# Causal masks added through 32x32 array tiles, and the first slots of a cross attention run beside the last slots of the attention before it

## The chip, the cores and the metric

The kernel runs on one core of one Trainium2 chip. The metric is the device time of one launch in microseconds (us), the median of several runs. The engines are TensorE (PE, its weight loads PEld), VectorE (DVE), ScalarE (ACT), GpSimd (POOL) and SyncE (SP, which issues the DMAs). They run side by side and meet only at semaphores; each of them takes its own instructions strictly in the order written.

## The reference, cut to what matters

Six layers change `x` of shape (B=16, T=128, D=128) one after the other. The change touches the first two and the fourth, all with H=16 heads of 8 channels:

```python
x = x + L0_attn(layernorm(x))        # first attention: causal mask, softmax over corr * fitness
x = x + L0_xattn(layernorm(x), ctx)  # cross attention: rotary q and k, no mask
x = x + L0_ffn(layernorm(x))         # hidden layer: one scale over the whole tensor
x = x + L1_attn(layernorm(x))        # causal attention
x = x + L1_xattn(ctx, layernorm(x))  # latent attention
x = x + L1_ffn(x)
# causal attention, per batch element and head
scores = jnp.where(kpos <= qpos, q @ k.T * scale, finfo.min)
out = softmax(scores) @ v
```

The first attention masks its correlations likewise (`corr * m`, then -1e10 where `m` is 0).

## The kernel before, in words

Each stage is one Python function per engine (`first_attention`, `cross_attention`, `hidden_layer`, `causal_attention`, `latent_attention`), written by hand as a software pipeline. A loop over slots `u` emits, for each engine, the steps of several batch elements at different depths. A slot handles one half (8 heads) of one batch element; there are NU = 32 halves. `Until.wait_ge` puts a semaphore wait in front of the next instruction. Nothing but these waits and the written order decides what runs when.

**PSUM.** `sA` and `sB` are two banks each and single buffered: scores and transposed scores of one half. `OB` holds the values product and the denominators, `M[0..2]` everything small.

**A pair.** `a_pair` (first attention) and `pair` (cross and causal attention) write the scores of one half into `sA` and the transposed scores of another into `sB`, with stationary operands of 32 rows. In the trace this is four matmuls `sA<-zz`, `sB<-zz` that start within 0.02 us, twice (an f32 matmul is two instructions). Where the stage has a causal mask, a matmul `put(halfA[k], identb, mask)` goes ahead: a bf16 identity of 128x128 against a mask of 128x512, one for each bank. That is two in a slot of the first attention (`hide`, on `sA` alone) and four in a slot of the causal attention (`causal_q` on `sA`, `causal_k` on `sB`). The cross attention has none.

**First attention, slot u.** PE: masks and `a_pair` (waits `a_bz` from POOL, `a_T` from ACT, `a_W` from DVE), then in even slots `a_front`, `a_rows`, `dens`, `a_values`, in odd slots `a_sums`, `values`, and the output projection into `M[2]`. ACT: Tanh out of `sA`, Exp into `probs`. DVE: the product `a_W` (L1273) that frees `sB`, `quotient` (L1242, L1244), `normed` (L1157), `residual` (L1250). POOL: `affine_select` on `probs` (L988), the padded operands `zz` (L982, L995), `rstd` (L950, L954).

**Cross and causal attention, slot u.** PE: masks (causal only), `pair`, `shift` (subtracts the maxima in `sB`), `pv` (values and denominators of a whole element, even slots) or the projections of the next element (odd slots), and last `turn_max`. DVE: `maxima` (L1298, L1305, L1306) out of `sA`, then `turn_max` on PE turns them, ACT copies them (L773) and takes Exp out of `sB` (L781). POOL: `masked` makes `qkz` (L1012).

The PE loop of the first attention runs `u` from -8 to NU + 7, its last halves at depth; only after its end comes the cross attention's loop from -5 to NU + 3. The same holds on the other engines, with POOL clearing one third of `hT` (`p.memset`, L1017) between them.

```python
for u in range(-8, NU + 8):      # PE, first_attention
    a_pair(u)
...
for u in range(-5, NU + 4):      # PE, cross_attention
    pair("x", u, False, (("a_T", NU), ("a_W", NU)))
```

Of the kernel before, what the change touches and what calls it, by code (L numbers as in the profile page):

```python
# [14 lines left out]
H, HD = 16, 8  # L15
# [21 lines left out]
WIDE = ["identb", "hide", "causal_q", "causal_k", "sel", "sel2"]  # L37


def decoder(nc, x, ctx_in, mask, mask_t, sq_a, sq_x, sq_d, rows_a, rows_d, cols, ident_in, head_in, rope_in,  # L40
            wide_in, identb_in, w_gate, w_up, w_down, l_wq, l_wkv, l_wo, f1_w, out):
    stack = ExitStack()
    with stack:
# [43 lines left out]
        wide_sb = sb("wide_sb", [128, 5, 512], bf16)  # L87
        hide, causal_q, causal_k = (wide_sb[:, i, :] for i in range(3))
        sel = wide_sb[:, 3, :].rearrange("p (i k) -> p i k", i=GH)
        sel2 = wide_sb[:, 4, :].rearrange("p (i k) -> p i k", i=GH)  # L90
# [36 lines left out]
        n2, rlen, nt1, nt2 = (sb(n, [128, B * H]) for n in ("n2", "rlen", "nt1", "nt2"))  # L127
# [16 lines left out]
        vz = many(3, "vz", [128, G, 160])  # L144
# [27 lines left out]
        lqT = [flat_p[2][:, i * 512:(i + 1) * 512].rearrange("p (j t) -> p j t", j=4) for i in range(2)]  # L172
        sqr = [flat_p[0][:, i * 512:(i + 1) * 512] for i in range(2)]
# [17 lines left out]
        bias_row = sb("bias_row", [1, B, T], bf16)  # L191
# [21 lines left out]
        def heads(t):  # L213
            return t.rearrange("p (g i e) -> p g i e", g=G, e=HD)

# [49 lines left out]
        def _(pe):  # L265
# [5 lines left out]

            def prologue():
# [77 lines left out]
            def values(ph, c):  # L350
                for i in range(GH):
                    for g in range(G):
                        put(OB[rows32(g), 0:T], vz[c % 3][:, g, 32 * i:32 * i + 32], probs[c % 3][:, GH * g + i, :],
                            start=i == 0, stop=i == GH - 1)

            def dens(ph, c):
                for i in range(GH):
                    for g in range(G):
                        last = put(OB[rows32(g), T:2 * T], izero[:, 32 * i:32 * i + 32], probs[c % 3][:, GH * g + i, :],
                                   start=i == 0, stop=i == GH - 1)  # L360
                last.then_inc(s_(ph + "_pv"), 1)

            def first_attention():
# [3 lines left out]
                for u in range(-8, NU + 8):  # L367
# [10 lines left out]
                    else:  # L378
# [11 lines left out]
                        if 0 <= c < B:  # L390
                            pe_until.wait_ge("a_oT", c + 1)
                            pe_until.wait_ge("a_vz", min(c + 4, B))
                            put(M[2][:, D:2 * D], oT[c % 2][:, :], SQ["a0_o"]).then_inc(s_("a_wo"), 1)
                    if u == -4:
                        weights()


            def pair(ph, u, causal, before):
                us, on_s, on_t = u + 1, 0 <= u + 1 < NU, 0 <= u < NU
                if on_s:  # L400
# [4 lines left out]
                    if causal:  # L405
                        for k in range(2):
                            put(halfA[k], identb[:, :], causal_q, stop=False)
                if on_t:
# [3 lines left out]
                    if causal:  # L412
                        for k in range(2):
                            put(halfB[k], identb[:, :], causal_k, stop=False)
# [36 lines left out]
            def cross_attention():  # L451
                pe.wait_ge(s_("in_c"), IN_C)
                for u in range(-5, NU + 4):
                    pair("x", u, False, (("a_T", NU), ("a_W", NU)))
                    if 0 <= u < NU:
                        shift("x", u)
                    if u % 2 == 0:
                        c = (u - 2) // 2
                        if 0 <= c < B:
                            if c == 0:  # L460
                                pe_until.wait_ge("a_oT", B)
                            pv("x", c)
                    else:
                        f = (u + 5) // 2
                        if 0 <= f < B:
                            if f == 0:
                                pe_until.wait_ge("a_abT", B)
                            pe_until.wait_ge("a_xn", f + 1)
                            pe_until.wait_ge("x_vz", f - 1)
                            pe_until.wait_ge("x_xcT", f)  # L470
                            transpose(M[0][:, 0:T], xn_all[:, f, :], ident[:, :])
                            transpose(M[0][:, T:2 * T], ctx[:, f, :], ident[:, :]).then_inc(s_("x_T"), 1)
                        f = (u + 3) // 2
                        if 0 <= f < B:
                            pe_until.wait_ge("x_xcT", f + 1)
                            pe_until.wait_ge("x_rope", f)
                            if f == 0:
                                pe_until.wait_ge("a_den", B)
                            for i, (w, s) in enumerate((("x0_q", 0), ("x0_qswap", 0), ("x0_k", 1), ("x0_kswap", 1))):
                                last = put(M[1][:, i * T:(i + 1) * T], SQ[w], xcT[f % 2][:, s, :])  # L480
                            last.then_inc(s_("x_qk"), 1)
                        c = (u - 3) // 2
# [1064 lines left out]
```

## Time and profile before

| | us |
|---|---|
| median of 3 runs | 878.55 (878.38 to 878.92) |
| the profiled execution's own time | 879.52 |
| its span in the profile | 877.8 |
| PE busy / DVE busy / ACT busy / POOL busy | 724.8 / 612.9 / 375.2 / 366.9 |
| first attention, even stretch | 66 to 170 |
| transition | 170 to 220 |
| cross attention, even stretch | 220 to 310 |
| its end and the hidden layer | 310 to 372 |
| causal attention: start, even stretch, end | 372 to 392, to 504, to 528 |
| latent attention and last layer | 528 to 878 |

A row of the timeline is: start in us, duration in us, engine, line, operation, output<-input, shapes, count, and in square brackets the engine's idle time ahead of it with what ended it. The granted clock of TensorE is given as a share of 2.4 GHz: 1.00 is that level, 0.50 is 1.2 GHz, values between are a mean over a stretch. All matmuls go through one helper, so their line is L270; they are told apart by their operands. `big` is the buffer behind `tt` and `hT`, `wide_sb,identb` are the masks.

### The profile page before, as it was taken

To read this page: it belongs to the slowest core of one execution; us is meant where nothing else is said; L and a number is where in the kernel's file an instruction comes from. 1 tells how busy PE (TensorE), PEld (TensorE's weight loads), DVE (VectorE), ACT (ScalarE), POOL (GpSimd) and SP (SyncE) were. 2 spreads that over 40 slices of the span, in tenths; PEclk is the share of its full clock that TensorE was granted. 3 is DMA by queue.
4 is the path that set the end of the run, shared out by engine and by line. 5 is a ranking of instruction groups with operands and counts; after the bars stand their busy time and mean duration, and the time that the engine had idled before them with its cause. 6 is when DMAs were issued, how large, how long until landed. Compare 5 with 4: busy or idle time off the path is not lost.

```text
span 877.8 us, 20108 instructions
## 1 busy us (share of the span) xinstructions
PE 724.8 (83%) x7904; PEld 469.3 (53%) x7948; DVE 612.9 (70%) x1455; ACT 375.2 (43%) x724; POOL 366.9 (42%) x571
## 2 busy tenths in 40 slices
PE   3399999977999965288998985999999989999984
PEld 3245665545666642145555552566666666665663
DVE  5757999964999976447777652467776777677654
ACT  1246556412444425023333333455555555555530
POOL 7216666534454425755664312133223322333220
PEclk9999999977999995579999996999999999999995
DMA  8000000000000000000000000000000000000000
GB/s 273 2 1 3 3 2 1 3 2 1 3 1 3 2 1 1 0 1 2 2 2 2 2 1 1 1 1 4 4 5 7 4 4 4 4 4 5 4 7 6
DMA packets 8640, 8.36 MB, mean 10 GB/s; under 512 B 1186, under 2 KB 7266, under 8 KB 8547
## 3 DMA queue, kind: packets, MB, share of 16 engines
q1 hardware_dynamic: 8546, 7.08, 2.6%
q8 instruction: 64, 1.05, 0.5%
q14 instruction: 30, 0.24, 0.1%
HBM read 6.03 MB, written 1.05 MB: 8 GB/s over the span
## 4 chain that ended last, share of the span: by engine, by line
PE 67%; DVE 16%; issue 6%; POOL 5%; ACT 4%; DMA 0%; SPq 0%; ACTq 0%; POOLq 0%; DVEq 0%
PE sA L270 20%; PE M L270 17%; PE OB L270 16%; PE sB L270 9%; DVE mx L1298 3%; DVE lmx L1399 2%; PE M L610 2%; DVE mm_hl L1305 1%; ACT lrow L874 1%; PE M L633 1%; DVE big L1273 1%; DVE rden L1242 1%; DVE big L1356 1%; DVE hmax L1359 1%; POOL rs L954 1%
## 5 line engine op out<-in xcount | busy, mean ns | idle before, releaser
L1298 DVE TENSOR_REDUCE mx<-sA 128x8 f32<-128x1024 f32 x64 | 78.2, 1222 | 49.9 <-PE sA L270 48.5
L781 ACT ACTIVATE probs<-sB 128x1024 f32<-128x1024 f32 x64 | 65.5, 1024 | 96.5 <-PE sB L270 96.5
L1095 POOL TENSOR_TENSOR big<-big,lr 128x512 f32<-128x512 f32 x48 | 48.7, 1042 | 90.3 <-ACT lr L881 90.3
L950 POOL TENSOR_SCALAR rs<-mom 128x1 f32<-128x1 f32 (+1 forms) x100 | 19.6, 196 | 145.2 <-DVE mom L1154 138.2
L270 PE MATMUL sA<-zz,qk 32*128 32x512 f32 x256 | 76.2, 669 | 3.3 <-POOL zz L1012 3.3
L270 PE MATMUL sB<-zz,qk 32*128 32x512 f32 x256 | 74.8, 658 | 0.0
L1012 POOL TENSOR_TENSOR zz<-qk,head_sb 128x512 f32<-128x512 f32 x64 | 65.2, 1040 | 16.8 <-ACT qk L836 15.5
L270 PE MATMUL M<-lwkv,xcT 128*128 128x512 f32 x128 | 70.6, 637 | 0.3 <-ACT probs L855 0.3
L954 POOL TENSOR_TENSOR rs<-rs,col_sb 128x1 f32<-128x1 f32 (+1 forms) x100 | 56.8, 568 | 8.3
L270 PE MATMUL OB<-probs,vz 128*32 128x128 f32 x1536 | 52.4, 278 | 5.1 <-DVE oT L1244 3.7
L1242 DVE RECIPROCAL rden<-OB 128x128 f32<-128x128 f32 x48 | 45.8, 954 | 10.6 <-PE OB L270 10.4
L1399 DVE TENSOR_REDUCE lmx<-sA 128x4 f32<-128x1024 f32 x32 | 39.1, 1223 | 19.6 <-PE sA L270 19.6
L270 PE MATMUL OB<-probs,izero 128*32 128x128 f32 x1536 | 52.7, 279 | 0.0
L988 POOL TENSOR_SCALAR_AFFINE_SELECT probs<-probs 128x1024 f32<-128x1024 f32 x32 | 34.9, 1092 | 34.1 <-ACT probs L765 34.0
L1157 DVE TENSOR_SCALAR xn_all<-x_res,mom,rs 128x128 f32<-128x128 f32 x80 | 40.2, 526 | 12.8 <-POOL rs L954 12.8
L765 ACT ACTIVATE probs<-big 128x1024 f32<-128x1024 f32 x32 | 33.7, 1055 | 34.9 <-DVE big L1273 34.9
L1273 DVE SCALAR_TENSOR_TENSOR big<-big,sB 128x1024 f32<-128x1024 f32 x32 | 38.9, 1215 | 12.4 <-PE sB L270 12.4
L270 PEld LDWEIGHTS OB<-probs,vz 128*32 128x32 f32 x1536 | 40.6, 111 | 11.5 <-issue 5.0
L270 PEld LDWEIGHTS OB<-probs,izero 128*32 128x32 f32 x1536 | 42.7, 112 | 3.6 <-issue 1.7
L742 ACT ACTIVATE big<-sA 128x1024 f32<-128x1024 f32 x32 | 32.8, 1024 | 22.9 <-PE sA L270 22.9
L270 PE MATMUL sA<-wide_sb,identb 128*128 128x512 bf16 x86 | 31.4, 409 | 11.3 <-POOL zz L1012 4.1
L270 PEld LDWEIGHTS sB<-mT_sb,wide_sb 32*128 32x128 bf16 x512 | 20.9, 94 | 36.9 <-issue 30.0
(279 smaller groups left out, 1811.3 us busy)
## 6 DMA issues: line engine op xcount, KB each, us to landing
x_res<-x_dram SPq DMA_DIRECT2D x4, 256.0 KB, 3.1
out_dram<-x_res SPq DMA_DIRECT2D x16, 64.0 KB, 1.5
wide_sb<-wide_in_dram SPq DMA_DIRECT2D x1, 640.0 KB, 4.9
lwkv<-l_wkv_dram SPq DMA_DIRECT2D x1, 512.0 KB
sqx_sb<-sq_x_dram SPq DMA_DIRECT2D x1, 384.0 KB, 5.2
rope_sb<-rope_in_dram SPq DMA_DIRECT2D x1, 320.0 KB, 6.6
sqd_sb<-sq_d_dram SPq DMA_DIRECT2D x1, 256.0 KB
lwq<-l_wq_dram SPq DMA_DIRECT2D x1, 256.0 KB
```

The costliest lines, as they stand in the source:

```text
L270: return nc.tensor.matmul(dst, lhsT, rhs_, start=start, stop=stop, skip_group_check=True)
L765: a(half_of(probs[c % 3], u), half_of(tt[c % 4], u), ACT.Exp, scale=0.25).then_inc(s_("a_P"), 1)
L781: a(half_of(probs[c % 3], u), sB[:, :].rearrange("p (h t) -> p h t", t=T), ACT.Exp, scale=SCALE)\
L954: p.tensor_tensor(dst[1], dst[0], half, ALU.pow).then_inc(s_(done), 1)
L988: p.affine_select(out=part, in_=part, compare_op=ALU.is_ge, fill=0.0, base=0, pattern=[[0, 8], [1, T]], channel_multiplier=-1).then_inc(s_ ...
L1012: p.tensor_tensor(qkz[f % 2][:, i, :, :], repeated(qk[f % 2][:, i, :], GH), spanned(head_of, T), ALU.mult).then_inc(s_(ph + "_qkz"), 1)
L1095: p.tensor_tensor(qkn[n % 2][:, k, :].rearrange("p (h e) -> p h e", e=LD), qkr[n % 2][:, k, :].rearrange("p (h e) -> p h e", e=LD), spanne ...
L1157: return v.tensor_scalar(dst, src, mv, r, ALU.subtract, ALU.mult)
L1242: link(v.reciprocal(rden[:, :], OB[:, T:2 * T]))
L1273: v.scalar_tensor_tensor(w, w, 1.0, sB[:, :], ALU.add, ALU.mult).then_inc(s_("a_W"), 1)
L1298: v.tensor_reduce(mx[hf][:, :], sA[:, :].rearrange("p (h t) -> p h t", t=T), AX.X, ALU.max)\
L1399: v.tensor_reduce(lmx[w][:, :], sA[:, :].rearrange("p (m k) -> p m k", k=2 * T), AX.X, ALU.max)\
```

## The change

**Masks.** A new PE function `add_masks` takes the place of the 128x128 identity matmuls. For each bank there are four matmuls of 32 rows by 32 columns with 512 columns of moving data. Bank `b` reads row block `(g + b) % 4` for its output rows `g`, from a copy of the mask that is rolled by `32 b` rows. So `wide_sb` grows from 5 to 8 matrices of 512 bf16. In `pair` the masks of both banks now stand behind both waits.

**Transition.** All loops of the first attention end at slot NU + 5, and `cross_attention(u)` is now one slot. It is called at the end of each slot of the first attention from `u = NU - 5` on, as slot `u - NU`; the rest runs in a loop from slot 6. `probs` is used with an offset of one in the cross attention (`probs_of`), and `vz` has a fourth buffer. `turn_max` of the cross attention waits for the first attention's residual additions out of `M[2]` in each slot, the first attention's last projections wait for `x_mTs`, and DVE's first two `oT` of the cross attention wait for `a_wo`.

**Moved or re-used.** POOL's clearing of `hT` goes to the start of the hidden layer. `n2, rlen, nt1, nt2` and `bias_row` lie in buffers that exist already; `bias_row` is written once `d_ST` is complete.

```diff
+            def add_masks(banks):
+                for g in range(G):
+                    for b, bank, m in banks:
+                        r = (g + b) % G
+                        put(bank[rows32(g), :], identb[rows32(r), rows32(r)], m[b][rows32(r), :], stop=False)
...
-                    for k in range(2):
-                        last = put(halfA[k], identb[:, :], hide, stop=False)
+                    add_masks([(k, halfA[k], hide) for k in range(2)])
...
-                for u in range(-8, NU + 8):
+                for u in range(-8, NU + 6):
...
+                            pe_until.wait_ge("x_mTs", u - NU + 1)
                             put(M[2][:, D:2 * D], oT[c % 2][:, :], SQ["a0_o"]).then_inc(s_("a_wo"), 1)
...
+                    if u - NU >= -5:
+                        cross_attention(u - NU)
...
-                if u == 0:
-                    pe_until.wait_ge(*before)
+                pe_until.wait_ge(*before)
                 put(M[2][rows64(u % 2), 0:T], mm_hl[:, rows64(u % 2)], identb[:, :]).then_inc(s_(ph + "_mT"), 1)
...
-                        turn_max("x", u + 1, ("a_x", B))
+                    turn_max("x", u + 1, ("a_x", min((u + NU - 3) // 2, B)))
...
+                if ph == "x" and c < 2:
+                    dve_until.wait_ge("a_wo", B - 1 + c)
...
-                p.memset(hT[:, CH - 1, :], 0.0).then_inc(s_("h_clear"), 1)
...
             def hidden_layer():
+                p.memset(hT[:, CH - 1, :], 0.0).then_inc(s_("h_clear"), 1)
```

On PE in the causal attention, from one `turn_max` to the `shift` behind the next pair, before (shapes are output rows by columns):

```order
L270 MATMUL M2<-identb,mm_hl 64x128 [waits x_mm]
L270 MATMUL sA<-wide_sb,identb 128x512 [waits x_mx,x_qkz]
L270 MATMUL sA<-wide_sb,identb 128x512
L270 MATMUL sB<-wide_sb,identb 128x512 [waits x_P]
L270 MATMUL sB<-wide_sb,identb 128x512
L270 MATMUL sA<-zz0,qk0 128x512
```

and now:

```order
L275 MATMUL M2<-identb,mm_hl 64x128 [waits b_h,x_mm]
L275 MATMUL sA<-wide_sb,identb 32x512 [waits x_P,x_mx,x_qkz]
L275 MATMUL sA<-wide_sb,identb 32x512
L275 MATMUL sB<-wide_sb,identb 32x512 x2
L275 MATMUL sA<-wide_sb,identb 32x512 x2
L275 MATMUL sB<-wide_sb,identb 32x512 x2
L275 MATMUL sA<-wide_sb,identb 32x512 x2
L275 MATMUL sB<-wide_sb,identb 32x512 x2
L275 MATMUL sA<-wide_sb,identb 32x512 x2
L275 MATMUL sB<-wide_sb,identb 32x512 x2
L275 MATMUL sA<-zz0,qk0 128x512
```

Four matmuls of the full array became sixteen of one 32x32 tile each, and the wait for ACT's Exp (`x_P`) moved ahead of the first of them.

On PE at the end of the first attention (last `values` and projections, then the first transposes of the cross attention), before:

```order
L270 MATMUL OB<-probs2,izero 32x128 x16
L270 MATMUL OB<-probs0,vz0 32x128 [waits a_oT,a_vz,a_sel]
L270 MATMUL OB<-probs0,vz0 32x128 x15
L270 MATMUL M2<-sqa_sb,oT0 128x128 [waits a_vz,a_oT]
L270 MATMUL OB<-probs0,izero 32x128 x16
L270 MATMUL M2<-sqa_sb,oT1 128x128 [waits a_vz,a_oT]
L471 MATMUL M0<-ident,xn_all 128x128 [waits a_xn,a_abT,in_c]
L472 MATMUL M0<-ident,ctx 128x128
```

and now, from the same denominators (`izero`) on:

```order
L275 MATMUL OB<-probs2,izero 32x128 x16
L275 MATMUL sA<-zz0,qk0 128x512 [waits a_W,x_mx,x_qkz]
L275 MATMUL sB<-zz0,qk0 128x512
L275 MATMUL sA<-zz0,qk0 128x512
L275 MATMUL sB<-zz0,qk0 128x512
L275 MATMUL sB<-mT_sb,wide_sb 128x128 [waits x_mTs]
L275 MATMUL sB<-mT_sb,wide_sb 128x128 x7
L275 MATMUL M2<-identb,mm_hl 64x128 [waits a_x,x_mm]
L275 MATMUL OB<-probs0,vz3 32x128 [waits a_oT,a_vz,a_sel]
L275 MATMUL OB<-probs0,vz3 32x128 x15
L275 MATMUL M2<-sqa_sb,oT0 128x128 [waits x_mTs,a_vz,a_oT]
```

The cross attention's pairs of slots 0 and on now stand between the last steps of the first attention, and its transposes stand further ahead, behind slot 27.

## Rows read from the trace of the kernel before

**Rows 1.** The page, part 4: share of the last-ending chain by engine

```profile
PE 67%; DVE 16%; issue 6%; POOL 5%; ACT 4%; DMA 0%; SPq 0%; ACTq 0%; POOLq 0%; DVEq 0%
```

**Rows 2.** Stretches: length, busy PE, PEld, DVE, ACT, POOL, granted clock, DMA, GB/s

```profile
66.00:170.00 104.00, 99.38 (x1590) 61.22 (x1613) 91.49 (x175) 62.78 (x89) 68.30 (x88) 1.00 0.01 2
170.00:220.00 50.00, 37.90 (x441) 24.73 (x442) 29.89 (x55) 11.46 (x19) 21.76 (x29) 0.76 0.01 2
392.00:504.00 112.00, 101.67 (x1486) 62.72 (x1499) 83.01 (x199) 39.57 (x86) 63.65 (x106) 1.00 0.01 2
```

**Rows 3.** Timeline of the first attention, DVE and PE

```profile
157.20 1.22 DVE L1273 SCALAR_TENSOR_TENSOR big<-big,sB 128x1024 f32<-128x1024 f32 x1 [0.43 <-PE sB L270]
...
162.68 1.21 DVE L1273 SCALAR_TENSOR_TENSOR big<-big,sB 128x1024 f32<-128x1024 f32 x1
...
163.59 0.38 PE L270 MATMUL sA<-wide_sb,identb 128*128 128x512 bf16 x1
...
164.03 0.66 PE L270 MATMUL sA<-zz,abT 32*128 32x512 f32 x1
...
165.26 1.22 DVE L1273 SCALAR_TENSOR_TENSOR big<-big,sB 128x1024 f32<-128x1024 f32 x1 [0.43 <-PE sB L270]
...
173.25 1.22 DVE L1273 SCALAR_TENSOR_TENSOR big<-big,sB 128x1024 f32<-128x1024 f32 x1 [0.37 <-PE sB L270]
```

**Rows 4.** Timeline of the causal attention, PE and POOL

```profile
441.03 0.69 PE L270 MATMUL sA<-zz,qk 32*128 32x512 f32 x1
...
441.05 0.69 PE L270 MATMUL sB<-zz,qk 32*128 32x512 f32 x1
...
444.54 0.24 PE L270 MATMUL M<-identb,mm_hl 128*64 128x128 bf16 x1
...
445.68 0.69 PE L270 MATMUL sA<-zz,qk 32*128 32x512 f32 x1
...
446.52 2.04 POOL L1012 TENSOR_TENSOR zz<-qk,head_sb 128x512 f32<-128x512 f32 x2
...
448.86 0.24 PE L270 MATMUL M<-identb,mm_hl 128*64 128x128 bf16 x1
```

**Rows 5.** The same timeline, the pair of two slots later

```profile
450.00 0.69 PE L270 MATMUL sA<-zz,qk 32*128 32x512 f32 x1
```

**Rows 6.** Timeline of the cross attention, PE

```profile
220.21 0.24 PE L270 MATMUL M<-identb,mm_hl 128*64 128x128 bf16 x1
220.39 0.69 PE L270 MATMUL sA<-zz,qk 32*128 32x512 f32 x1
```

**Rows 7.** Timeline of the causal attention, PE, the values product

```profile
446.98 1.08 PE L270 MATMUL OB<-probs,vz 128*32 128x128 f32 x32
```

**Rows 8.** Timeline of the transition, PE

```profile
183.95 2.08 PE L270 MATMUL sB<-zz,abT 32*128 32x512 f32 x4
...
203.20 1.56 PE L270 MATMUL sA<-zz,qk 32*128 32x512 f32 x4 [3.34 <-POOL zz L1012]
...
211.26 1.22 PE L270 MATMUL sA<-zz,qk 32*128 32x512 f32 x1
```

**Rows 9.** Groups by line and shape: count, busy us, mean ns, idle before

```profile
L1242 DVE RECIPROCAL rden<-OB 128x128 f32<-128x128 f32 x48 | 45.8, 954 | 10.6 <-PE OB L270 10.4
...
L1333 DVE TENSOR_TENSOR gz<-M,rope_sb 128x512 f32<-128x512 f32 x16 | 11.0, 688 | 1.8 <-PE M L270 1.8
```

**Rows 10.** Timeline, POOL and DVE: the clearing of hT, and the last `normed`

```profile
198.01 1.80 POOL L1017 MEMSET big<- 128x2048 f32 x1
...
198.10 1.80 DVE L1157 TENSOR_SCALAR xn_all<-x_res,mom,rs 128x128 f32<-128x128 f32 x1 [0.95 <-POOL rs L954]
...
326.90 0.35 DVE L1157 TENSOR_SCALAR xn_all<-x_res,mom,rs 128x128 f32<-128x128 f32 x1 [0.95 <-POOL rs L954]
```

**Rows 11.** Timeline of the start, POOL

```profile
0.78 1.77 POOL L958 MEMSET vz<- 128x640 f32 x3 [0.29 <-POOLq L1538]
...
8.99 0.19 POOL L950 TENSOR_SCALAR rs<-mom 128x4 f32<-128x4 f32 x1 [1.22 <-DMA head_sb<-head_in_dram]
```

More of the change, by code:

```diff
@@ L86, in decoder @@
         cos_sin, block1 = rope_sb[:, 0:4 * T], rope_sb[:, 4 * T:4 * T + 128]
[L87 to L90, printed above, removed]
+        wide_sb = sb("wide_sb", [128, 8, 512], bf16)
+        hide, causal_q, causal_k = ({b: wide_sb[:, i + b, :] for b in range(lo, lo + 2)}
+                                    for i, lo in ((0, 0), (2, 0), (2, 2)))
+        sel = wide_sb[:, 6, :].rearrange("p (i k) -> p i k", i=GH)
+        sel2 = wide_sb[:, 7, :].rearrange("p (i k) -> p i k", i=GH)
         ones = sb("ones", [128, 128])
@@ L172, in decoder @@
         lqT = [flat_p[2][:, i * 512:(i + 1) * 512].rearrange("p (j t) -> p j t", j=4) for i in range(2)]
+        n2, rlen, nt1, nt2 = (flat_p[1][:, i * B * H:(i + 1) * B * H] for i in range(4))
         sqr = [flat_p[0][:, i * 512:(i + 1) * 512] for i in range(2)]
@@ L411, in pair @@
                         pe_until.wait_ge(*before[1])
-                    if causal:
-                        for k in range(2):
-                            put(halfB[k], identb[:, :], causal_k, stop=False)
+                if causal:
+                    add_masks([(k, halfA[k], causal_q) for k in range(2) if on_s]
+                              + [(2 + k, halfB[k], causal_k) for k in range(2) if on_t])
                 for k in range(2):
@@ L449, in project @@
                 put(OB[:, 2 * T:3 * T], oT[c % 2][:, :], SQ[w]).then_inc(s_(ph + "_wo"), 1)
[L451 to L482, printed above, removed]
-                        if 0 <= c < B:
-                            project("x", c, "x0_o")
-                        if 0 <= f < B:
-                            pe_until.wait_ge("x_xcT", min(f + 2, B))
-                            put(M[0][:, 2 * T:3 * T], xcT[f % 2][:, 1, :], SQ["x0_v"]).then_inc(s_("x_v"), 1)
-                    if 0 <= u + 1 < NU:
-                        turn_max("x", u + 1, ("a_x", B))
@@ L694, in _ @@
             first_attention()
-            cross_attention()
+            for u in range(6, NU + 4):
+                cross_attention(u)
             hidden_layer()
@@ L737, in first_attention @@
             def first_attention():
-                for u in range(-8, NU + 1):
+                for u in range(-8, NU + 6):
                     ua = u + 5
@@ L928, in _ @@
             first_attention()
-            cross_attention()
+            for u in range(6, NU):
+                cross_attention(u)
             hidden_layer()
@@ L976, in first_attention @@
             def first_attention():
-                for u in range(-8, NU + 8):
+                for u in range(-8, NU + 6):
                     c = (u + 1) // 2
@@ L1104, in _ @@
             first_attention()
-            cross_attention()
+            for u in range(6, NU + 5):
+                cross_attention(u)
             hidden_layer()
@@ L1254, in first_attention @@
             def first_attention():
-                for u in range(-8, NU + 8):
+                for u in range(-8, NU + 6):
                     if u % 2:
@@ new lines, in cross_attention @@
+            def cross_attention(u):
+                if u == -5:
+                    dve.wait_ge(s_("in_c"), IN_C)
+                if u % 2:
+                    c = (u - 3) // 2
+                    if 0 <= c < B:
+                        quotient("x", c)
+                    c = (u - 5) // 2
+                    if 0 <= c < B:
+                        dve_until.wait_ge("x_rs", c + 1)
+                        normed(xn_all[:, c, :], x_res[:, c, :], mom[:, c, 0:1], rs[:, c, 1:2])\
+                            .then_inc(s_("x_xn"), 1)
+                        dve_until.wait_ge("x_xn", c + 1)
+                        v.tensor_reduce(amax[:, c:c + 1], xn_all[:, c, :], AX.X, ALU.max, apply_absolute_value=True)\
+                         .then_inc(s_("x_amax"), 1)
+                else:
+                    c = (u - 4) // 2
+                    if 0 <= c < B:
+                        residual("x", c, OB[:, 2 * T:3 * T])
+                if 0 <= u + 1 < NU:
+                    maxima("x", u + 1)
+                f = (u + 3) // 2
+                if u % 2 and 0 <= f < B:
+                    dve_until.wait_ge("x_qk", f + 1)
+                    dve_until.wait_ge("x_rot", f - 1)
+                    v.tensor_tensor(rp[f % 2][:, :, :, :].rearrange("p k w t -> p (k w t)"), M[1][:, :], cos_sin,
+                                    ALU.mult).then_inc(s_("x_rope"), 1)
@@ L1472, in _ @@
             first_attention()
-            cross_attention()
+            for u in range(6, NU + 6):
+                cross_attention(u)
             hidden_layer()
```

175 lines of the change are left out of this document (96 added, 79 removed).

## The prediction, made before the changed kernel ran

> **What bounds the kernel now.** I began with the chain that ended last: PE holds 67% of it, DVE 16% [rows 1]. Such shares mix stages, so the busy times by stretch came next [rows 2]. In the even part of the first attention PE is busy 99.4 of 104 us and DVE 91.5, so it isn't clear which of them sets the pace. In the causal attention PE has 101.7 of 112 and DVE 83.0. In the transition nobody is full: of 50 us PE is busy 37.9 at a mean clock of 0.76, DVE 29.9. Then I read the timelines for what each pair waits for.
>
> First attention: the pair at 164.03 starts 0.14 us after DVE's product of 162.68 + 1.21 = 163.89 ended, the product that frees `sB`. The last mask matmul, at 163.59, was through its 512 columns (0.21 us) at 163.80 [rows 3]. So that pair waits for DVE, and masks end just under that cover. The best evidence is where masks stop: from slot 27 on there are none. DVE's product of an even slot comes at 157.20, 165.26 and 173.25, so 8.06 us with masks and 7.99 without [rows 3].
>
> Causal attention: two slots take 450.00 - 441.03 = 8.97 us [rows 4, 5]. From `turn_max` to the pair it takes 445.68 - 444.54 = 1.14 us [rows 4], where the cross attention, which has no masks, takes 220.39 - 220.21 = 0.18 [rows 6]. Four masks cost 0.96 us in every slot. They stand between `turn_max`, which waits for the maxima of the pair before (445.68 to 448.86, 3.18 us), and the next pair. Nothing hides them.
>
> **The masks in the causal attention.** The matmuls go through four tiles' rows and four tiles' columns at once, if the array lets them. No row shows 32x32 tiles, so both ends are bounds. Of the 0.96 us, 4 x 512 columns at 2.4 GHz are 0.85, and 0.1 is the gap at the change to the pair's 32-row form. The nearest rows: four 32-row matmuls start within 0.02 us of each other, and 32 of 128 rows by 32 columns pass in 1.08 us, 34 ns each [rows 4, 7]. With 10 ns between starts the sixteen need 15 x 0.01 + 0.213 = 0.36 us and the set costs 0.47; with 34 ns they need 0.72 and the set 0.83. A saving then between 0.13 and, with no spacing at all, 0.64 us a slot. I take 0.49, the pair's spacing, since these tiles differ in rows from one matmul to the next as the pair's do.
>
> What is late next: POOL. `qkz` ends at 446.52 + 2.04 = 448.56, and PE's masks that wait for it start at 448.86 + 0.18 = 449.04 [rows 4]. That leaves 0.41 us after the semaphore, and this chain starts at the pair of 441.03, so only one of the two mask sets lies in it. Two slots therefore save the smaller of 2 x 0.49 and 0.41 + 0.49, which is 0.90 us. Over 31 slots with full sets: 15.5 x 0.90 = 14.0. At the stage's start two sets run at half clock and gain about twice as much, and two half sets exist: 1.2 more. Sum **-15.2** (bounds -4 and -18). The wait for Exp that now stands ahead of the `sA` masks holds nothing up: that Exp is over about a microsecond before `turn_max`.
>
> The Trainium skill (TensorE: Matmul & The Clock Gate, Measured speedup vs the span model) gives sixteen 32x32 tiles with 512 columns 10.6 times the speed of one after another, with some 4 ns for each further tile. By that figure the set would save 0.57 us, and the causal stage 15.5 x 0.98 + 1.2 = 16.4. No row here shows it.
>
> **The masks in the first attention.** The two slots with and without differ by 0.07 us, so 13 such double slots can give at most 0.9. In the fill ahead of slot 0 there are five sets, of which about three lie on the path at 0.1 to 0.3 each. Bounds +1 (an extra change of tile shape that shows) and -3; I take **-1.0**.
>
> **The transition.** Before, from the last pair of the first attention at 183.95 to the cross attention's pair of slot 3 at 220.39 it is 36.4 us [rows 6, 8]. Now the slots are shared. Prices: pair to `turn_max` 3.18 us [rows 4]; values or denominators 0.95 [rows 7]; quotient 0.95 + 0.3 = 1.25, rotation 0.69 [rows 9]; an addition of the residual about 0.3.
> - Slot 31: pair 1.15, values 0.95, projection 0.2, first scores to `turn_max` 3.18. That `turn_max` now waits for `a_x`, behind DVE's rotation and residual: 1.0. Sum 6.5.
> - Slot 32: denominators 1.0, then 3.2: 4.2.
> - Slot 33: quotient 1.4 with its semaphore, because DVE reaches it only after the maxima; values and projection 1.2; 3.2; rotation and residual 1.0: 6.8.
> - Slot 34: denominators 1.0, 3.2, quotient 1.4, the cross attention's first values and denominators 1.9 (they wait for `a_oT`), projection 0.3: 7.8.
>
> Together 25.3 us, so 11.1 less. Given back: the same `a_x` wait once more in slot 35, 0.8, and DVE work left over from the first attention in slots 35 to 37, 0.8. That makes 9.5 at full clock. But PE would stay idle for 1 to 3 us at three places, and after such gaps the clock was at half: the pair at 211.26 took 1.22 us, that of 441.03 took 0.69 [rows 4, 8]. Some 10 us of PE work are on this path; if a fifth of it runs at half clock that is 2. Sum **-7.5**. Bounds: nothing, if half the path runs at half clock and the shared slots stall each other, and -13, with every step as priced and a faster start.
>
> **The clearing of hT.** It goes from the transition to the point where DVE's last `normed` of the cross attention runs. At 198.01 the memset ran beside a `normed` that took 1.80 us; the one at 326.90 took 0.35 [rows 10]. Both begin as POOL's `rs` ends, so the hidden layer starts **+1.45** later (0 to 2). In the transition its going is in the sum above.
>
> **At no cost.** One more memset of `vz`, 0.59 us, under POOL's idle 1.22 us ahead of 8.99 [rows 11]; without that cover it would cost its 0.59. The larger `wide_sb` lands long before PE needs it, near 40 us. `bias_row` waits for something long past. The latent attention has no change.
>
> Sum: -15.2 - 1.0 - 7.5 + 1.45 = -22.2 us. On the profiled execution's own 879.52 (span 877.8) that gives 857.3; the median of the runs is 0.97 lower, so **856.3**.
>
> **Rivals.**
> - *The overlap is given back.* The first attention's tail and the new `a_x` waits stall the cross attention until nothing is left. For it: DVE is in order, and each odd slot chains quotient, maxima, rotation, residual. Against: DVE is idle 20 of 50 us now [rows 2]. Time 863.8.
> - *Tiles of one bank take turns.* The four tiles of a bank sit in different rows. If they can't write one bank together, sixteen tiles need four rounds of 0.213 = 0.85 us and the causal stage keeps its time; in the first attention two banks need 0.85 instead of 0.43, less the 0.14 of cover, in 13 slots, and about 1 in the fill: +5. Time 878.5 - 7.5 + 1.5 + 5 = 877.5. Each round here still covers four banks, and no row shows two row tiles on one bank. The Trainium skill (TensorEngine Tiling, Gotcha 1: PSUM Pressure) says that different row tiles cannot access the same bank at once; by that rule the outcome is this one.
> - *Slower: weight loads one by one.* Each tile has its own weight load. If load and matmul are not overlapped and a tile costs 0.1 us, a set takes 16 x 0.1 + 0.2 = 1.8 us: +0.95 x 31 = 29, first attention +10. Time near 910. It turns from gain to loss at about 55 ns from start to start; against it stand the 34 ns of [rows 7], with a load each. This is also how it would be if the masks did not run side by side at all.
>
> **How the numbers follow.** Forecast case 0.74, overlap given back 0.12, banks take turns 0.09, slower 0.05. The first two are faster: 0.86, and 0.01 of the third makes 0.87. Within 0.2% (1.8 us, about what a measurement of this kernel can tell from no change) is most of the third case, 0.06. Slower is the fourth and a little of the third, 0.07. The range takes in the forecast case with its unknown tile spacing and clock, and the second case: 847 to 869.
>
> **What would show it.** In the causal attention: `turn_max` to pair about 0.65 us instead of 1.14, two slots near 8.07. At equal 1.14 the bank rival is right, above 1.4 the slower one. First attention: two slots still 8.0. Transition: the cross attention's slot 3 pair some 25 us behind the last pair of the first attention. Hidden layer: a `normed` of 1.8 us at its start. I would be wrong above all if the tiles don't overlap, or if PE's clock stays at half through slots 31 to 36.

## The result, and the profile after

The changed kernel takes 869.19 us (median of 7 runs, 865.77 to 873.12) against 878.92 before: ratio 0.9895, 95% interval 0.9869 to 0.9922. It is 1.05% faster, 9.7 us, where 22.2 were forecast, and lies just outside the range. The profiled execution took 871.75 us, its span 869.6. The page, busy times and chain, where [rows 1] had PE at 67% and DVE at 16%:

```profile
PE 706.1 (81%) x8523; PEld 462.7 (53%) x8524; DVE 624.1 (72%) x1455; ACT 375.0 (43%) x724; POOL 367.9 (42%) x572
PE 57%; DVE 27%; issue 7%; ACT 4%; POOL 4%; DMA 0%; SPq 0%; ACTq 0%; POOLq 0%; DVEq 0%
```

DVE's busy time rose by 11 us though it has no new work. That is the first sign: its operations got longer.

Where the time went is read from DVE's landmarks, in us between the starts of two of its instructions (profiled executions):

| stretch | before | after | difference | forecast |
|---|---|---|---|---|
| start to the first product of the first attention | 63.41 | 65.50 | +2.09 | within -1.0 |
| first to last product | 122.66 | 122.40 | -0.26 | -1.0 with the row above |
| last product to the cross attention's maximum 6 | 42.75 | 39.26 | -3.49 | -7.5 |
| maximum 6 to 31 | 87.79 | 87.85 | +0.06 | 0 |
| maximum 31 to gscale (hidden layer) | 13.03 | 16.10 | +3.07 | +1.45 |
| gscale to the first causal maximum | 46.82 | 46.12 | -0.70 | 0 |
| causal attention, first to last maximum | 140.96 | 131.77 | -9.19 | -15.2 |

Timeline of after, PE in the causal attention (columns as in [rows 4]):

```profile
429.71 0.24 PE L275 MATMUL M<-identb,mm_hl 128*64 128x128 bf16 x1 [0.79 <-DVE mm_hl L1327]
429.88 0.39 PE L275 MATMUL sA<-wide_sb,identb 32*32 32x512 bf16 x2
...
429.93 0.39 PE L275 MATMUL sB<-wide_sb,identb 32*32 32x512 bf16 x2
430.25 0.69 PE L275 MATMUL sA<-zz,qk 32*128 32x512 f32 x1
...
433.76 0.24 PE L275 MATMUL M<-identb,mm_hl 128*64 128x128 bf16 x1
...
434.30 0.69 PE L275 MATMUL sA<-zz,qk 32*128 32x512 f32 x1
```

The sixteen tiles start within 0.05 us of each other. From `turn_max` to the pair it takes 434.30 - 433.76 = 0.54 us, where it was 1.14 [rows 4]: each set saves 0.60 us, more than the 0.49 forecast. The Trainium skill (TensorEngine Tiling, Gotcha 1: PSUM Pressure) says that different row tiles can't access the same bank at once. Here four of them write one bank, each its own 32 output rows, and nothing waits: the measurement decides.

DVE and POOL of the same stretch of after:

```profile
426.86 1.22 DVE L1319 TENSOR_REDUCE mx<-sA 128x8 f32<-128x1024 f32 x1
428.12 0.54 DVE L1326 CAST mm_hl<-mx 128x8 bf16<-128x8 f32 x1
428.70 0.96 DVE L1327 TENSOR_TENSOR mm_hl<-mx,mm_hl 128x8 bf16<-128x8 f32 x1
...
430.76 1.25 DVE L1174 TENSOR_SCALAR xn_all<-x_res,mom,rs 128x128 f32<-128x128 f32 x2
...
433.18 0.17 DVE L1326 CAST mm_hl<-mx 128x8 bf16<-128x8 f32 x1
433.38 0.17 DVE L1327 TENSOR_TENSOR mm_hl<-mx,mm_hl 128x8 bf16<-128x8 f32 x1
...
435.49 1.22 DVE L1319 TENSOR_REDUCE mx<-sA 128x8 f32<-128x1024 f32 x1
```

```profile
427.59 2.04 POOL L1030 TENSOR_TENSOR zz<-qk,head_sb 128x512 f32<-128x512 f32 x2
...
430.51 0.83 POOL L1075 TENSOR_TENSOR lrow<-big,sc 128x384 f32<-128x384 f32 x1
```

Two slots take 435.49 - 426.86 = 8.63 us, not 8.07, and DVE waits for nothing in them: between its instructions lie gaps of 0.02 to 0.04 us. The pair of `mm_hl` operations takes 0.17 and 0.17 us alone; beside POOL's `zz` it takes 0.54 and 0.96, and ends at 429.66 as `zz` ends at 429.63. `turn_max` follows at once. The two `normed` meet POOL's product for `hq` and take 1.25. In the kernel before DVE stood so:

```profile
446.87 1.22 DVE L1298 TENSOR_REDUCE mx<-sA 128x8 f32<-128x1024 f32 x1 [1.23 <-PE sA L270]
448.13 0.46 DVE L1305 CAST mm_hl<-mx 128x8 bf16<-128x8 f32 x1
448.62 0.17 DVE L1306 TENSOR_TENSOR mm_hl<-mx,mm_hl 128x8 bf16<-128x8 f32 x1
```

It had idle stretches of 1.23, 0.22 and 0.21 us in two slots, and its cast already ended (448.59) with POOL's `zz` (448.56 [rows 4]). Of the 1.66 us of idle time, longer operations now take 1.3 and the shorter cycle the rest.

The transition in after, PE, against [rows 8] and [rows 6]:

```profile
185.87 1.13 PE L275 MATMUL sB<-zz,abT 32*128 32x512 f32 x4 [0.40 <-DVE big L1292]
...
196.94 0.24 PE L275 MATMUL M<-identb,mm_hl 128*64 128x128 bf16 x1 [1.89 <-DVE mm_hl L1327]
...
198.22 1.30 PE L275 MATMUL OB<-probs,vz 128*32 128x128 f32 x32 [1.04 <-DVE oT L1263]
...
200.18 1.22 PE L275 MATMUL sA<-zz,qk 32*128 32x512 f32 x1
...
204.93 0.22 PE L275 MATMUL M<-identb,mm_hl 128*64 128x128 bf16 x1 [0.45 <-DVE x_res L1269]
...
210.53 1.94 PE L275 MATMUL OB<-probs,vz 128*32 128x128 f32 x32 [3.08 <-DVE oT L1263]
...
215.57 1.22 PE L275 MATMUL sA<-zz,qk 32*128 32x512 f32 x1
```

The shared slots take 215.57 - 185.87 = 29.7 us: less than the 36.4 before, more than the 25.3 forecast. Two idle stretches wait for DVE's quotient, and behind both TensorE runs at half clock: the granted clock is 0.60 on average from 198.22 to 201.90 and 0.50 from 210.53 to 217.60 (a pair of 1.22 us, values of 1.94).

Start of the hidden layer in after, DVE and POOL:

```profile
326.92 1.80 DVE L1174 TENSOR_SCALAR xn_all<-x_res,mom,rs 128x128 f32<-128x128 f32 x1 [0.95 <-POOL rs L970]
```

```profile
326.83 1.80 POOL L1059 MEMSET big<- 128x2048 f32 x1
```

That is as forecast, from 0.35 to 1.80 us [rows 10]. The rest of the +3.07 is half clock in the last slots of the cross attention (values of 1.94 us at 315.17), which is there in some executions and not in others.

The fill of the first attention in after, PE, DVE, POOL:

```profile
51.60 0.48 PE L306 MATMUL OB<-ident,f1d 128*128 128x128 f32 x1 [1.35 <-DVE f1d L1166]
```

```profile
50.53 1.01 DVE L1166 TENSOR_TENSOR f1d<-f,f6s 128x128 f32<-128x128 f32 x1
```

```profile
50.31 1.09 POOL L1011 TENSOR_TENSOR zz<-abT,head_sb 128x512 f32<-128x512 f32 x1 [6.35 <-ACT abT L763]
```

The faster masks bring this `zz` forward, onto DVE's last operation on `f1d`.

My theory: (A) in the causal attention DVE is full, stretched by POOL's products, so TensorE's shorter time is mostly not on the path; (B) the transition lost its gain to the place of two quotients in DVE's order, and to the half clock behind the idle stretches; (C) the fill loses to the collision; (D) the clearing costs 1.45. The rival to all of them: TensorE sets the pace, and what is missing is its clock alone.

### The profile page after: what moved, and what is told of

It reads as the page before. It is cut to its first block, busy times and chain, and to the rows that moved or that the text cites. A ratio compares the mean times of both kernels' runs of the same rounds, so it can differ in the third digit from the quotient of the medians.

```text
span 869.6 us, 21367 instructions
## 1 busy us (share of the span) xinstructions
PE 706.1 (81%) x8523; PEld 462.7 (53%) x8524; DVE 624.1 (72%) x1455; ACT 375.0 (43%) x724; POOL 367.9 (42%) x572
## 3 DMA queue, kind: packets, MB, share of 16 engines
HBM read 6.42 MB, written 1.05 MB: 9 GB/s over the span
## 4 chain that ended last, share of the span: by engine, by line
PE 57%; DVE 27%; issue 7%; ACT 4%; POOL 4%; DMA 0%; SPq 0%; ACTq 0%; POOLq 0%; DVEq 0%
PE sA L275 18%; PE M L275 15%; PE OB L275 12%; PE sB L275 7%; DVE mx L1319 5%; DVE big L1292 4%; DVE mm_hl L1326 2%; DVE lmx L1420 2%; DVE rden L1259 2%; PE M L623 2%; DVE fitr L1307 1%; ACT lrow L889 1%; DVE mm_hl L1327 1%; DVE xn_all L1174 1%; PE M L646 1%
## 5 line engine op out<-in xcount | busy, mean ns | idle before, releaser
L1319 DVE TENSOR_REDUCE mx<-sA 128x8 f32<-128x1024 f32 x64 | 78.1, 1221 | 34.0 <-PE sA L275 31.6
L275 PE MATMUL sA<-zz,qk 32*128 32x512 f32 x256 | 78.3, 686 | 0.0
L275 PE MATMUL sB<-zz,qk 32*128 32x512 f32 x256 | 77.3, 678 | 0.0
L1174 DVE TENSOR_SCALAR xn_all<-x_res,mom,rs 128x128 f32<-128x128 f32 x80 | 44.5, 579 | 11.9 <-POOL rs L970 11.9
L275 PEld LDWEIGHTS OB<-probs,vz 128*32 128x32 f32 x1536 | 40.9, 112 | 13.7 <-issue 5.4
L275 PE MATMUL sA<-zz,abT 32*128 32x512 f32 x128 | 39.3, 687 | 3.5 <-DVE big L1292 3.5
```

What stands on the lines that cost most here:

```text
L275: return nc.tensor.matmul(dst, lhsT, rhs_, start=start, stop=stop, skip_group_check=True)
L1174: return v.tensor_scalar(dst, src, mv, r, ALU.subtract, ALU.mult)
L1319: v.tensor_reduce(mx[hf][:, :], sA[:, :].rearrange("p (h t) -> p h t", t=T), AX.X, ALU.max)\
```

## The experiments

All times are medians, to be held against 869.19 for the changed kernel and about 878.6 before.

### One part of the change alone

The first kernel is the one before with `add_masks`, the larger `wide_sb` and the two re-used buffers; the second is the changed one with

```diff
-                    add_masks([(k, halfA[k], hide) for k in range(2)])
+                    for k in range(2):
+                        last = put(halfA[k], identb[:, :], hide[0], stop=False)
```

and the same for both masks in `pair`, where those of `sA` stand ahead of the wait for Exp again.

> The kernel before with the masks through 32x32 tiles and nothing else of the change (the two re-used buffers come along, to make room for the larger mask array). Theory (gain of the masks capped by a cycle of DVE and POOL in the causal attention): the causal attention alone gives its 9.2 us, two slots of its even part 8.6 us instead of 8.97; the first attention gives nothing and starts about 1.5 us later, because the fill now meets POOL's zz with DVE's f1d: about 871.5 us in all. Rival (the loss in the fill comes with the overlap or by chance): no shift of the product L1273 in the first attention, about 870. Rival (masks and overlap need each other, the overlap gives the 9.7 us): 877 or more.

> The changed kernel with the 128x128 identity matmuls put back for all masks; the overlap, the fourth buffer of values and the moved clearing stay. Theory: the transition gives 3 to 4 us, the clearing takes 1.5 back: about 877 us, causal attention at 8.97 us for two slots as before, and no 1.5 us lost in the fill. Forecast on record: transition -7.5 and clearing +1.5, so 873. Rival (without the late start of the first attention the transition gives its full 7.5 us): 873 also, told apart by the stretch from the last pair of the first attention to the cross attention's slot 3 pair: 25 us for the forecast, about 30 for the theory.

Masks alone: 871.01 us (ratio 0.9923, 0.9899 to 0.9948). The transition is as before, last product to maximum 6 in 42.8 us. The causal attention takes 130.84 us (-10.1), the first product comes at 65.41 (+2.0), so the late start is there with the masks alone. Overlap alone: 873.01 us (0.9945, 0.9926 to 0.9964), lower than the 877 I expected. Its transition takes 38.3 us, the causal attention 140.89, the first product comes at 63.38. The two parts do not need each other.

### The causal attention: POOL's order, and no masks

```diff
+                        f = (u + 2) // 2
+                        if 0 <= f < B:
+                            pool_until.wait_ge("d_qkT", f + 1)
+                            masked("d", f, "x_ST")
                         f = (u + 8) // 2
                         if 0 <= f < B:
                             rstd("c_mom", "c_rs", f + 1, mom[:, f, 1:2], (rs[:, f, 0:1], rs[:, f, 1:2]))
-                        f = (u + 2) // 2
-                        if 0 <= f < B:
-                            pool_until.wait_ge("d_qkT", f + 1)
-                            masked("d", f, "x_ST")
```

> The changed kernel with one edit on POOL in the causal attention: in an even slot the two halves of zz come ahead of rs of the next element instead of behind it. Theory (the cycle through POOL's zz and DVE's small operations that end only with it sets the pace): zz no longer lies beside mm_hl, so mm_hl takes 0.17 us each instead of 0.54 and 0.96, the wait of 0.79 us ahead of turn_max goes, two slots fall from 8.62 to between 7.6 and 8.1 us, in all 5 to 9 us less: 860 to 864. Rival (TensorE sets the pace): no change, 869. Rival (the collision only moves to DVE's residual and moments, which lie on the same chain): 8.6 us still, 869, with the residual and normed longer instead.

862.53 us (0.9804, 0.9782 to 0.9827), 6.7 less. The causal attention takes 125.16 us instead of 131.77. DVE and POOL of this kernel:

```profile
420.31 0.29 DVE L1413 TENSOR_TENSOR x_res<-x_res,down 128x128 f32<-128x128 f32 x1
...
421.56 1.22 DVE L1319 TENSOR_REDUCE mx<-sA 128x8 f32<-128x1024 f32 x1 [0.42 <-PE sA L275]
422.82 0.17 DVE L1326 CAST mm_hl<-mx 128x8 bf16<-128x8 f32 x1
423.03 0.17 DVE L1327 TENSOR_TENSOR mm_hl<-mx,mm_hl 128x8 bf16<-128x8 f32 x1
...
428.28 1.08 DVE L1413 TENSOR_TENSOR x_res<-x_res,down 128x128 f32<-128x128 f32 x1
...
429.82 1.19 DVE L1319 TENSOR_REDUCE mx<-sA 128x8 f32<-128x1024 f32 x1
```

```profile
420.41 2.09 POOL L1030 TENSOR_TENSOR zz<-qk,head_sb 128x512 f32<-128x512 f32 x2 [1.48 <-ACT qk L851]
...
428.17 2.08 POOL L1030 TENSOR_TENSOR zz<-qk,head_sb 128x512 f32<-128x512 f32 x2 [1.28 <-ACT qk L851]
```

With `zz` earlier both `mm_hl` take 0.17 us. Over maxima 12 to 20 of the stage two slots take 7.86 us on average, where it was 8.62. The collision does move, as the second rival said, to an addition of the residual (0.29 in one double slot, 1.08 in the next; the two slots shown, with this collision, take 8.26), but costs less there. So A's place is right, and no order of POOL's tried here is free of it.

> The changed kernel with no mask in the causal attention at all (its scores start from the products, so that stage computes an unmasked attention; the rest is as it was). It asks what masks of no cost would bring. Theory (in the even part DVE is busy without a gap over the whole 8.62 us of two slots, its own work stretched where it lies beside POOL's products, so TensorE's time there is no longer on the path): two slots stay within 0.15 us of 8.62 up to about index 53 of the maxima; only the last ten slots, where POOL has no hq to make, and the start, gain about 0.37 us each: 3 to 5 us in all, 865. Rival (TensorE sets the pace, as the forecast had it): each slot gives the whole 0.37, two slots 7.9, in all 11 us: 858.

865.41 us (0.9848, 0.9815 to 0.9880); the edit leaves out the call of `add_masks` in `pair`, so this kernel computes an unmasked attention there. DVE in it:

```profile
424.49 1.19 DVE L1316 TENSOR_REDUCE mx<-sA 128x8 f32<-128x1024 f32 x1
425.72 0.80 DVE L1323 CAST mm_hl<-mx 128x8 bf16<-128x8 f32 x1
426.55 0.96 DVE L1324 TENSOR_TENSOR mm_hl<-mx,mm_hl 128x8 bf16<-128x8 f32 x1
...
433.11 1.19 DVE L1316 TENSOR_REDUCE mx<-sA 128x8 f32<-128x1024 f32 x1
```

Two slots: 8.62 us, the same as with tiles. What TensorE saves, DVE loses again: its cast grew from 0.54 to 0.80 us, since it starts earlier and still ends with the first half of `zz`. The causal attention takes 128.11 us, 3.7 less: 2.8 from maximum 20 on, in the last slots, where POOL has no `hq` to make, the rest at its start. (Up to maximum 12 the stage took 53.0 to 55.2 us in executions that have the same code there.) TensorE doesn't set the pace of the even part.

The Trainium skill (SBUF — State Buffer, Who interferes with whom) states this rule: DVE and GpSimd share one pair of ports, held for a whole instruction. A cast, or a `tensor_scalar`, in a two-port mode contends with GpSimd, and so does a `tensor_tensor` with both inputs in SBUF when GpSimd's instruction reads SBUF; a `tensor_reduce` never does. By that rule the trace agrees: `mx` keeps its 1.22 us inside `zz` (421.56 in `zz_first`), and `oT<-OB,rden`, with one input in PSUM, takes 0.29 in all 48 instances of after, 22 of which start inside a product of POOL; cast, `mm_hl<-mx,mm_hl`, `f1d<-f,f6s`, `x_res<-x_res,down` and `normed` are stretched. So the engines meet not only at semaphores: DVE and POOL meet in these operations too.

### The transition: DVE's order, and TensorE kept busy

```diff
                             residual("a", c, M[2][:, D:2 * D])
+                        if B - 2 <= c + 1 < B:
+                            quotient("a", c + 1)
```

(and `quotient("a", c)` of the odd slots ends at `c < B - 2`).

> The changed kernel with one edit on DVE: the first attention's last two quotients are taken in slots 32 and 34, ahead of the cross attention's maxima, instead of in slots 33 and 35 behind them. Theory (the transition lost its gain because TensorE idles 1.04 and 3.08 us for these quotients and then runs at half clock): both idle stretches go, the values at 198.22 and 210.53 come about 1 and 3 us earlier, most of the half clock behind them goes too; the stretch from the last pair of the first attention to the cross attention's slot 3 pair falls from 29.7 to 23 to 25 us, in all 4 to 7 us less: 862 to 865. Rival (the clock is low there whatever the idle stretches are): 1 to 3 us less. Rival (the cross attention's maxima are pushed back by the same 1.25 us): 869.

860.90 us (0.9814, 0.9793 to 0.9835), 8.3 less. PE in it:

```profile
198.75 1.08 PE L275 MATMUL OB<-probs,vz 128*32 128x128 f32 x32
...
200.18 0.69 PE L275 MATMUL sA<-zz,qk 32*128 32x512 f32 x1
...
206.59 1.08 PE L275 MATMUL OB<-probs,vz 128*32 128x128 f32 x32
...
209.56 0.69 PE L275 MATMUL sA<-zz,qk 32*128 32x512 f32 x1
```

Both waits for the quotient are gone, and in this execution the half clock too. Last product to maximum 6 takes 30.2 us instead of 39.3; last pair (187.79) to the pair of slot 3 takes 21.8, less than the 23 to 25 expected and than my forecast of 25.3. Not all of the 9.1 us belongs to the order: up to 3.8 is clock, since executions with DVE's order unchanged reached 35.5 (below).

> The changed kernel with spare matmuls in the transition, into columns of M0 that nobody reads: 5 ahead of the first attention's last values, 12 ahead of the cross attention's first. The order of the real work and its waits stay. Theory (the half clock at 199 to 202 and 210 to 217 follows TensorE's idle stretches of 1.04 and 3.08 us; half of what the transition lost is that clock, half the idle itself): the values at 198.22 and 210.53 still wait for oT at the same times, but then run at full clock, the pair of slot 3 comes 3 to 5 us earlier: 864 to 866. Rival (the clock falls there for another reason, such as the work of the stretch before): half clock still, 869, or slower by what the spare matmuls delay.

The spare matmuls are `put(M[0][:, 3 * T:4 * T], ident, ident)`. 867.68 us (0.9871, 0.9848 to 0.9894). PE in it:

```profile
201.12 1.38 PE L275 MATMUL M<-ident 128*128 128x128 f32 x10
202.43 1.08 PE L275 MATMUL OB<-probs,vz 128*32 128x128 f32 x32
...
210.08 2.94 PE L275 MATMUL M<-ident 128*128 128x128 f32 x24
213.23 1.08 PE L275 MATMUL OB<-probs,vz 128*32 128x128 f32 x32 [0.21 <-DVE oT L1270]
```

No half clock here; last product to maximum 6 takes 34.4 us, 4.8 less than in after. The median gained only 1.5 us, which the spread of the runs doesn't tell from none. That the idle stretches cause the half clock is not shown by this: in the next kernel TensorE idles the same 3.08 us and stays at 2.4 GHz. In the kernel with three edits, below, DVE's order is that of `quot_early`, and half clock still comes behind `turn_max`, where TensorE idled 1.88 us (1.89 in `quot_early`, at full clock):

```profile
197.64 1.94 PE L275 MATMUL OB<-probs,vz 128*32 128x128 f32 x32
```

### The clearing, and the fill

Out of POOL's `hidden_layer` and into ACT's (whose input, times zero, is `ctx`):

```diff
-                p.memset(hT[:, CH - 1, :], 0.0).then_inc(s_("h_clear"), 1)
...
+                act_until.wait_ge("a_Y", B)
+                a(hT[:, CH - 1, :], ctx[:, :, :].rearrange("p b t -> p (b t)"), ACT.Copy, scale=0.0)\
+                    .then_inc(s_("h_clear"), 1)
```

> The changed kernel with the clearing of the last third of hT on ACT, at the end of its cross attention (a Copy with scale 0), instead of on POOL at the start of the hidden layer. Theory (the hidden layer starts 1.45 us late because DVE's last normed lies beside POOL's memset): that normed takes 0.35 us again, the scales come 1.4 to 1.5 us earlier, 867.7. Rival (the memset was hidden by something else): 869.

864.36 us (0.9849, 0.9822 to 0.9876). DVE in it:

```profile
322.88 0.35 DVE L1176 TENSOR_SCALAR xn_all<-x_res,mom,rs 128x128 f32<-128x128 f32 x1 [0.95 <-POOL rs L973]
```

and PE in its transition:

```profile
210.26 1.08 PE L275 MATMUL OB<-probs,vz 128*32 128x128 f32 x32 [3.08 <-DVE oT L1265]
...
213.23 0.69 PE L275 MATMUL sA<-zz,qk 32*128 32x512 f32 x1
```

The `normed` is back at 0.35 us, and maximum 31 to gscale takes 14.37 us instead of 16.10, both with half clock in the last slots. The median fell by 4.8, three times that. In this execution the transition took 35.5 us instead of 39.3, because both the values behind the idle stretch of 3.08 us and the pair behind them ran at full clock (granted 1.00 from 210.26 to 214.00).

On POOL, ahead of the first attention's `zz`; and in the second kernel the diff of `a_pair` shown above, alone:

```diff
+                            if c == 1:
+                                pool_until.wait_ge("w_fp6", 1)
                             pool_until.wait_ge("a_arg", 2 * (c - 2) + 2)
```

> The changed kernel with one wait on POOL in the fill of the first attention: the padded operand zz of the second element waits until DVE has written f1d. Theory (the faster masks move that zz from 51.3 to 50.3, onto DVE's last operation on f1d, which then takes 1.01 instead of 0.29 us; TensorE waits 1.35 us for it and stays at half clock longer): f1d takes 0.29 us, the first product prod of the stage comes near 56.0 instead of 58.2, the even part starts about 1.5 us earlier: 867.5. Rival (it is the tiles themselves or the clock that cost the time in the fill): prod at 58, 869. The stretches of half clock in the fill differ from one execution to the next, so the place is read from the profile and the time from the median.

> The changed kernel with only the first attention's masks put back to 128x128 identity matmuls; the causal attention keeps its tiles. Theory (these masks were hidden behind DVE's product in the even part, and in the fill the tiles bring a collision of zz with f1d and a longer stretch at half clock): the even part stays at 8.06 us for two slots, f1d takes 0.29 us, the first prod lies near 55.9 instead of 58.2, the first attention ends 1.5 to 2 us earlier: 867. Rival (the forecast's term for this stage, -1.0): the stage is about a microsecond slower without its tiles, 870.

864.53 us (0.9840, 0.9814 to 0.9865) and 865.01 us (0.9837, 0.9807 to 0.9867). The wait first, then the full-array masks, DVE in both:

```profile
49.92 0.29 DVE L1168 TENSOR_TENSOR f1d<-f,f6s 128x128 f32<-128x128 f32 x1
...
56.88 0.29 DVE L1300 TENSOR_TENSOR prod<-M,abT 128x128 f32<-128x128 f32 x1 [6.39 <-PE M L275]
```

```profile
50.70 0.29 DVE L1167 TENSOR_TENSOR f1d<-f,f6s 128x128 f32<-128x128 f32 x1
...
56.15 0.29 DVE L1299 TENSOR_TENSOR prod<-M,abT 128x128 f32<-128x128 f32 x1 [4.88 <-PE M L275]
```

From `f1d` to `prod` it is 7.69 us in after, 6.96 with the wait, 5.45 with the full-array masks (5.42 before). So the collision, which every profile with tiles and no such wait shows (1.01 us) and none with full-array masks does, is 0.7 us of the loss. The other 1.5 is TensorE at half speed for longer: `M<-big,gz` takes 1.94 us at 56.15 in after, 1.08 at 54.93 with the full-array masks. (I read this from durations: over this stretch of after the column of the granted clock says 1.00, but in the second profile of the same kernel, below, where `M<-big,gz` takes 1.94 too, it says 0.50.) That this second part belongs to the tiles is not shown. In the last kernel below, with full-array masks and `f1d` at 0.29, `M<-big,gz` took 1.94 as well, and from `f1d` to `prod` it was 7.27 us, its first product at 65.79; and in `zz_first` and `warm`, whose code of the fill is the changed kernel's, the first product came at 70.26 and 69.27 instead of 65.50. With the full-array masks the first attention's products span 122.93 us instead of 122.40: tiles give 0.5 us in its even part, and cost 0.7 in the fill by the collision; whether they cost more there stays open.

### The changed kernel once more, and the edits together

> The changed kernel itself once more. Its seven runs spread over 7.4 us (865.77 to 873.12), those of the kernel before over 3.9, and each edit of one small place lay 4 to 5 us under their median, where its place in the trace accounts for 1.5 to 2. Theory (TensorE's stretches of half clock in the fill, the transition and the end of the cross attention fall differently from one execution and one placement to the next, so the median of a few runs moves by some 2 us): 866 to 868. Rival (869.2 is its time, and the edits gained more than their places show): 869 to 870.

869.95 us (0.9902, 0.9869 to 0.9935): my theory falls, 869 to 870 is its time. In this profile maximum 31 to gscale takes 14.48 us, without half clock in the last slots: 1.45 more than the 13.03 before. So the clearing on ACT and the two edits of the fill gained 2 to 4 us more than their places show. A part of that can be the transition at full clock, seen in the profiles of all three (35.5 us) and in none of the five others that kept DVE's order and overlap (38.0 to 39.3); whether it is tied to the edits, and how, stays open.

> The changed kernel with three of the edits together: zz ahead of rs on POOL in the causal attention, the first attention's last two quotients ahead of the maxima, the clearing of hT on ACT. The three places lie in different stages, one behind another. Theory (their gains add up, each taken from the place in the traces: 6.0, 5.5 and 1.5 us): 869.2 - 13 = 856. Rival (a gain in an early stage is lost in a later one, as the causal attention's start could wait for something else): 860 or more.

> The same three edits, and the first attention's masks back to 128x128 identity matmuls. Theory (the fill gains 1.5 to 2 us more): 854. Rival (no difference from the kernel of three edits): 856.

The three edits: 850.81 us (0.9691, 0.9668 to 0.9715), 18.4 us under the changed kernel and 5 under what I expected. With the full-array masks in the first attention as well: 849.61 us (0.9671, 0.9647 to 0.9696); the difference of the last two is inside their spread. In the profile of the three edits, last product to maximum 6 takes 31.6 us, maximum 31 to gscale 13.03 as before, the causal attention 124.00. That is 3.9 us less in the transition than the 35.5 of executions that had half clock at the same one place: what DVE's order is worth at like clock.

## Why the prediction was wrong

- **Masks in the causal attention, price of a set: right in kind, low in size.** 0.60 us saved for 0.49. The bank rival and the slower rival fell with it.
- **Causal attention, "two slots therefore save the smaller of 2 x 0.49 and 0.41 + 0.49": this step failed.** I took POOL's `zz` to have 0.41 us of slack before it held anything. It held `turn_max` already: the cast of 448.13 ended with it, 0.29 us longer than alone, in the trace of before. And DVE had 1.66 us of idle time in two slots, which its own longer operations used up. Two slots gave 0.34 (8.97 to 8.63) instead of 0.90, the stage 9.2 instead of 15.2. The busy share hid this: 74 of 80 us for DVE in after (62 before) looks like room, but what is missing in it is the small gaps between instructions, not waits. Taking the masks out altogether gave nothing more there; moving `zz` gave 6.6.
- **Transition, the clock term of 2 us: this size failed too.** The order was priced rightly. The cross attention's first values start 210.53 - 204.93 = 5.60 us behind `turn_max` of slot 33, just the 1.0 + 3.2 + 1.4 of the sum, and the idle 3.08 us lie inside that. Up to `turn_max` of slot 32 (196.94) it took 11.1 us for 10.7. Slots 33 and 34, at half clock for the most part behind the quotients, took 8.0 and 10.6 us for 6.8 and 7.8, and behind the pair of slot 3 another 3.2 us were given back for 1.6. In `clear_act`, with only the first of the two stretches at half clock, slot 34 took 8.6 and 1.4 were given back. So one stretch at half clock costs 3.8 us (39.3 to 35.5), where I had 2 for the whole path. The half clock itself I had foreseen; that an idle stretch is what brings it, which the forecast assumed, is not shown.
- **First attention, -1.0: wrong sign.** The even part gave 0.26 us. The fill lost 2.1, 0.7 of it in a collision that I had not looked for, the rest at a lower clock that comes and goes between executions; the sum, +1.8, is beyond the +1 that the forecast allowed.
- **Clearing, +1.45: right,** in place and size. **At no cost** (the fourth `vz`, `wide_sb`, `bias_row`): right, POOL's idle time at the start took the memset (its `rs` starts at 8.99 in both).
- **Latent attention and last layer, no change:** right within 0.2 us.
- **A slip in the slower rival:** by its own terms it turns from gain to loss at about 42 ns from start to start (0.96 - 0.11 - 0.21 over 15), not 55. Nothing hangs on it: the sixteen start within 0.05 us together.

The differences add up: 6.0 in the causal attention, 4.0 in the transition, 2.8 in the first attention, 1.6 at the end of the cross attention, less 0.7 before the causal one, are 13.7 of the 13.8 us by which the last maximum came later than forecast (-8.4 for -22.2).

## What to carry to other kernels

Before a saving on one engine is multiplied by the number of slots, follow the cycle once round: if another engine waits for nothing between two of its own landmarks, the saving ends there, whatever the averages say. Read the durations of small operations of DVE for one that ends together with an operation of POOL; it is stretched, and any shift of either engine changes it. When two pipelines are laid over each other, the order inside the in-order engine decides: what the other engine needs first (here two quotients of 1.25 us) goes ahead of the new work.

## What was not expected of the hardware

Sixteen 32x32 tiles, four to a bank, start within 0.05 us. A 128x8 cast takes 0.17 us alone and up to 1.06 beside POOL's product (479.86 in after), a 128x8 subtraction 0.17 and 0.96. TensorE's clock fell to 1.2 GHz behind an idle stretch of 3.08 us in some executions and stayed at 2.4 GHz in others: the transition took 38.0 to 39.3 us in five profiles and 35.5 in three. The first product of the first attention came between 64.8 and 70.3 us in eight profiles of kernels with the same code up to it.
